# Two of the nine rows of a low part's subtraction moved from GpSimd to VectorE, in the fourth layer's convolution

## The edit

In the fourth layer (`TAIL` is 2 only if `fused`), GpSimd's subtraction covers rows 0 to 6 of a strip's nine, and a new VectorE instruction, `low_tail`, covers rows 7 and 8. It is issued for strip n + 3 behind the statistics of strip n, and has a semaphore of its own, `tail_done`, for which `below` and ScalarE's `normalise` now wait as well as for `lo_done`. The aggregate of an image's statistics is issued as before behind the last strip's statistics, ahead of the tail that follows there.

```diff
@@ conv16_phase
     CHAIN = 6
+    TAIL = 2 if fused else 0
+    BODY = UP_ROWS - TAIL
...
@@ scalar: normalise
                 act.wait_ge(lo_done, n + (N0 + 1))
+                if TAIL:
+                    act.wait_ge(tail_done, n + 1)
                 act.sem_inc(act_passed, 1)
...
@@ gpsimd: low
-                nc.gpsimd.tensor_tensor(inside(up[k][:, 1, :]), exact[k % 2][:, :, :], inside(up[k][:, 0, :]),
-                                        ALU.subtract).then_inc(lo_done, 1)
+                nc.gpsimd.tensor_tensor(inside(up[k][:, 1, :])[:, 0:BODY, :], exact[k % 2][:, 0:BODY, :],
+                                        inside(up[k][:, 0, :])[:, 0:BODY, :], ALU.subtract).then_inc(lo_done, 1)
...
@@ vector
+                dve.sem_inc(tail_done, 2)
...
+            def low_tail(b, s):
+
+                n, k = b * STRIPS + s, s % LB
+                dve.wait_ge(up_done, n * 2 + (N0 * 2 + 2))
+                nc.vector.tensor_tensor(inside(up[k][:, 1, :])[:, BODY:UP_ROWS, :], exact[k % 2][:, BODY:UP_ROWS, :],
+                                        inside(up[k][:, 0, :])[:, BODY:UP_ROWS, :], ALU.subtract).then_inc(tail_done, 1)
+
             def below(b, s):
 
                 n, k = b * STRIPS + s, s % LB
                 dve.wait_ge(lo_done, n + (N0 + 3))
+                if TAIL:
+                    dve.wait_ge(tail_done, n + 3)
...
+            def aggregate(b):
...
+
             def body(b, last):
                 after = None if last else dve.snap(b + 1)
                 for s in range(STRIPS):
...
                     finish(b, s)
...
+                    if s == STRIPS - 1:
+                        aggregate(b)
+                    n, s3, later = ahead(b, s, 3)
+                    if TAIL and not (last and later):
+                        low_tail(after if later else b, s3)
                 dve.wait_ge(stat_c, b + (Z + 1))
 
             for s in range(2):
+                if TAIL:
+                    low_tail(0, s)
                 below(0, s)
+            if TAIL:
+                low_tail(0, 2)
             strips(dve, body)
```

More of the change, by code:

```diff
@@ L100, in build @@
                               [one(f"stored{k}") for k in range(2)],
-                              *(one(name) for name in ("up_done", "lo_done", "whole", "edge_done",
+                              *(one(name) for name in ("up_done", "lo_done", "whole", "tail_done", "edge_done",
                                                        "shifted_hi", "pad_ready", "patched", "fixed", "stat_w", "stat_a",
@@ L796, in conv16_phase @@
         chain, to_group, from_group, to_act, from_act, mean_ready, rows_out = keep["group_sems"]
-        (loaded, old_loaded, tile_done, taken, stored, up_done, lo_done, whole, edge_done, shifted_hi, pad_ready,
+        (loaded, old_loaded, tile_done, taken, stored, up_done, lo_done, whole, tail_done, edge_done, shifted_hi, pad_ready,
          patched, fixed, stat_w, stat_a, stat_c) = keep["strip_sems"]
@@ L1116, in finish @@
                 ins.then_inc(stat_w, 1)
+            def aggregate(b):
+                dve.wait_ge(stat_w, b * STRIPS + (N0 + STRIPS))
+                dve.sem_inc(passed, 1)
+                nc.vector.bn_aggr(sample_mv[:, :], sample_stats[:, :, :, :].rearrange("p s n v -> p (s n v)")) \
+                    .then_inc(stat_a, 1)
+                dve.wait_ge(stat_a, b + (Z + 2))
+                nc.vector.tensor_scalar(keep["stats"][:, bass.ds(b, 1), :].rearrange("p n v -> p (n v)"),
+                                        sample_mv[:, :], 1.0, None, ALU.mult).then_inc(stat_c, 1)
             def body(b, last):
```

## What the kernel has to compute

```python
out = jnp.einsum('oi,bihw->bohw', proj_w[:, :, 0, 0], x) + proj_b[None, :, None, None]
h = jax.lax.conv_general_dilated(out, dw_w, window_strides=(1, 1), padding=((1, 1), (1, 1)),
        feature_group_count=C, dimension_numbers=('NCHW', 'OIHW', 'NCHW')) + dw_b[None, :, None, None]
mean, var = h.mean(axis=(0, 2, 3)), h.var(axis=(0, 2, 3))
h = (h - mean[None, :, None, None]) * jax.lax.rsqrt(var + BN_EPS)[None, :, None, None]
h = h * bn_g[None, :, None, None] + bn_b[None, :, None, None]
h = jax.nn.gelu(h, approximate=False)
offset = jnp.einsum('oc,bchw->bohw', off_w[:, :, 0, 0], h)
...
return _grid_sample_bilinear(x, grid)
```

## The kernel as it stood

| | before |
| --- | --- |
| median time | 10724.68 us |
| the profiled execution's own time | 10741.83 us |
| its span | 10740.0 us |
| PE busy | 9153.7 us (85%) |
| VectorE (DVE) busy | 8840.9 us (82%) |
| ScalarE (ACT) busy | 7365.0 us (69%) |
| GpSimd (POOL) busy | 5080.1 us (47%) |
| last matmul of the fourth layer's convolution starts | 8742.3 us |

### Its profile

How to read it: one execution, slowest core, us unless ns; L and a number is a source line. 1 busy time by engine, 2 the same in 40 slices (tenths; PEclk the granted TensorE clock), 3 DMA queues, 4 the chain that set the end, 5 groups by cost and what they waited for, 6 DMA issues and landing times. The chain is left out here.

```text
span 10740.0 us, 141906 instructions
## 1 busy us (share of the span) xinstructions
PE 9153.7 (85%) x47174; PEld 3972.1 (37%) x47174; DVE 8840.9 (82%) x8924; ACT 7365.0 (69%) x5265; POOL 5080.1 (47%) x1623
## 2 busy tenths in 40 slices
PE   0399997999899999999999999997699976666665
PEld 0133333555444444444444444442344432222222
DVE  8777777999768888888888888887677778888888
ACT  0377776999767777777777777775477765555555
POOL 2377775555422222222222222221355569999998
PEclk6699998999999999999999999998899997777777
DMA  9666665999826666666666666666888887777776
GB/s 365 240 228 228 228 229 191 297 297 293 230 79 194 204 212 210 206 213 209 206 214 207 206 216 206 206 217 208 242 254 255 254 269 272 274 273 274 273 272 228
DMA packets 780656, 2518.27 MB, mean 234 GB/s; under 512 B 68160, under 2 KB 464832, under 8 KB 596160
## 3 DMA queue, kind: packets, MB, share of 16 engines
q1 hardware_dynamic: 780608, 2517.68, 72.2%
HBM read 1575.79 MB, written 941.62 MB: 234 GB/s over the span
## 5 line engine op out<-in xcount | busy, mean ns | idle before, releaser
L1583 PE MATMUL ft_psb<-col_m,ft_zh 128*128 128x512 f16 x8192 | 2436.9, 379 | 0.0
L981 PE MATMUL l_ps<-l_up,l_w_hi 128*64 128x512 f16 x6144 | 1879.2, 381 | 172.3 <-DVE l_down L1084 94.7
L1641 POOL CAST ft_xh<-ft_raw 128x2048 f16<-128x2048 f32 x128 | 241.9, 1890 | 3470.7 <-DVE ft_raw L1738 3470.7
L981 PE MATMUL l_ps<-l_down,l_w_hi 128*64 128x512 f16 x6144 | 1882.1, 381 | 0.0
L1312 PE MATMUL sp_ps<-sp_h,sp_woff 128*128 128x512 f32 x2048 | 1229.3, 755 | 745.2 <-DVE sp_res L1368 737.4
L943 POOL TENSOR_TENSOR l_up<-l_exact,l_up 128x2304 f16<-128x2304 f32 x256 | 1137.2, 4442 | 1079.1 <-DVE l_down L1084 823.8
L1583 PE MATMUL ft_psb<-col_m,ft_zl 128*128 128x512 f16 x4096 | 1552.4, 379 | 0.0
L635 PE MATMUL l_ps<-l_pad,l_wt 128*64 128x512 f32 x6144 | 1320.7, 593 | 37.7 <-POOL l_pad L536 37.7
L1572 PE MATMUL ft_psa<-row_m,ft_xh 128*128 128x512 f16 x4096 | 1224.8, 381 | 48.4 <-DVE ft_zl L1732 31.0
L1732 DVE SCALAR_TENSOR_TENSOR ft_zl<-ft_psa,ft_zh 128x1024 f16<-128x1024 f32 x512 | 624.3, 1219 | 688.7 <-ACT ft_zh L1653 688.7
L981 PE MATMUL l_ps<-l_down,l_w_lo 128*64 128x512 f16 x3072 | 1168.0, 380 | 0.0
(11 more groups left out here) (287 smaller groups left out, 19779.7 us busy)
## 6 DMA issues: line engine op xcount, KB each, us to landing
x_dram<-l_res SPq DMA_DIRECT2D x256, 1024.0 KB, 4.7
ft_pair<-both_dram SPq DMA_DIRECT2D x256, 1024.0 KB, 7.8
l_raw<-x_dram SPq DMA_DIRECT2D x224, 864.0 KB, 8.3
l_raw<-in_xr SPq DMA_DIRECT2D x128, 1280.0 KB, 7.1
xs_raw<-in_xr SPq DMA_DIRECT2D x128, 1024.0 KB, 4.6
ft_raw<-x_dram SPq DMA_DIRECT2D x512, 256.0 KB, 8.1
both_dram<-ft_mg SPq DMA_DIRECT2D x512, 256.0 KB, 7.1
both_dram<-ft_an SPq DMA_DIRECT2D x512, 256.0 KB, 3.4
```

What stands on the lines that cost most here:

```text
L981: ins = nc.tensor.matmul(ps[half * HALF:(half + 1) * HALF, h, j, :], wts[:, half, kx, :], two[:, :, kx:kx + W], start=(kx == 0 and wts is ...
L1583: ins = nc.tensor.matmul(ps_b[:, i % 2, pc, :], z[i][:, wc, im * W + pc * P:im * W + (pc + 1) * P], col_m[:, half, wc, 1 - im:3 - im, :].r ...
```

## Measured

About level: a run takes 0.4% less time than it did.

The changed kernel takes 10677.52 us (median of 7 runs, 10673.9 to 10711.51) against 10724.68 us before (7 runs, 10719.75 to 10731.24): a ratio of 0.996, 95% interval 0.9949 to 0.997. That is 47 us less, where 83 us were forecast.

The account below looks back on a forecast made before the run. The GpSimd-VectorE ring paced 128 strips at 8.70 us; after the change ring, VectorE and TensorE lie at 7.7 to 8.0 us, taken as 8.05 us. Saving 0.65 us x 128 = 83 us: 10724.7 - 83 = 10642 us, range 10612 to 10685 us.

Parts of the forecast that it names:

- a ring: Fourth layer's convolution: GpSimd's low part, 4.48 us, then a 4.22 us wait for VectorE's copies; 8.70 us a strip, 7.70 us after.
- allowed TensorE up to 8.0 us: Fourth layer's convolution: TensorE, busy 92% of the time at granted clock 1.00, has at most 8.0 us of a strip.
- the size of the added work: VectorE's 512 more elements a strip, at about 1 ns an element from its additions: estimated 0.68 us.
- delays the next copies little: VectorE's tail stands behind the four statistics while GpSimd is still at its seven rows, so the next copies hardly wait.
- 8.05 us a strip: Strip time taken for the fourth layer's convolution, where three loops at 7.7 to 8.0 us meet; saving 0.65 us x 128.
- The forecast's way to the other side: VectorE's and GpSimd's subtractions follow each other: 8.38 us a strip, or 9.38 us and 10812 us if GpSimd stretches; slower 0.04.
- 0.3 to 0.5 us a strip for waits and for the end of the statistics together: Allowance on VectorE's 7.4 us a strip, for waits and the statistics' end between images, making 7.7 to 7.9 us.

## Review

### Why the prediction was right, and where it was not

**Forecast: a faster kernel, at 10642 us within 10612 to 10685 us.** It takes 10677.52 us: the direction and the range hold, the point is 35 us too low, and 47 us were saved instead of 83 us.

**Right: what paces the stage.** The forecast saw a ring in which GpSimd's subtraction and VectorE's copies follow each other, with TensorE close behind. With GpSimd's rows cut to seven and nothing put on VectorE (the low part of two rows left out), plain strips, those without extra work at an image's edge, fell from 8.45 us to 7.51 us, by all of the 0.94 us that GpSimd's instruction became shorter, and the kernel to 10624.7 us, where TensorE runs without a gap at a mean of 7.80 us a strip. The forecast had allowed TensorE up to 8.0 us.

**Right: the size of the added work.** The forecast put 512 elements at 0.68 us, from VectorE's shorter additions. The subtraction takes 0.70 us when GpSimd is idle.

**Wrong: that the subtraction runs while GpSimd is still at its seven rows and so "delays the next copies little".** This is the step that failed. The main cause of the measured outcome is that VectorE's subtraction is held until GpSimd's instruction ends, and then needs 0.55 us more: it lasts 1.65 us, not 0.70 us, in every plain strip. The next copies therefore start not behind GpSimd's end (3.47 us after its start) but behind the subtraction's (4.02 us), against 4.41 us before: 0.39 us of GpSimd's 0.94 us is kept. Adding VectorE's part alone, with GpSimd at nine rows, stretched it to 2.59 us and the kernel to 10792.33 us. Whether the two instructions overlapped by 0.81 us, 1.10 us or 2.04 us, 0.55 us of work was left when GpSimd ended: a slow-down by sharing would have left less, the longer they overlapped. Putting a one-operand statistics instruction of 0.68 us in its place, with the low part of the two rows left out, brought the kernel to 10636.24 us, 41 us less than with the subtraction. That this is only 6 us from the forecast is partly luck. The forecast took 8.05 us a strip, where that kernel's strips average 7.92 us. The hold costs 8.32 - 7.92 = 0.40 us a strip; 0.13 us of it was covered by a sum that was too high, and 0.27 us x 128 = 35 us was left as the miss.

The Trainium skill, "SBUF — State Buffer", section "SBUF: two separate sides", has VectorE and GpSimd contend for one port pair by an exclusive lock, kept for the whole instruction by whoever starts first, where VectorE's instruction is in a two-port mode, or has two SBUF inputs while GpSimd's reads SBUF. The traces agree: the subtraction ended 0.55 us behind GpSimd's end whether GpSimd took 3.47 us or 4.41 us. Which property of the subtraction matters stays open here. A one-operand statistics instruction was not held, but it also writes far less, and no run gave the subtraction itself a single operand. A second operand is not needed in every case either: the copy of statistics in the next paragraph has only one, and was held.

**Named, but not carried into the sum.** The forecast's way to the other side was that the two can't run beside each other, and it gave 8.38 us a strip for that if GpSimd doesn't stretch. The mean is 8.32 us. It was treated as a remote way to a slower kernel when it was the likely way to a smaller gain. The trace of the kernel before could have told. These are lines of its timelines, VectorE's and then GpSimd's:

```profile
8196.42 0.42 DVE L1099 TENSOR_TENSOR l_res<-l_res,l_last_row 128x256 f32<-128x256 f32 x1
...
8200.65 0.48 DVE L1130 TENSOR_SCALAR stats<-l_sample_mv 128x2 f32 x1
8201.76 1.23 DVE L1080 COPY l_down<-l_up 128x4128 f16<-128x4128 f16 x1 [0.62 <-DVE stats L1130]
```
```profile
8196.43 4.68 POOL L943 TENSOR_TENSOR l_up<-l_exact,l_up 128x2304 f16<-128x2304 f32 x1 [4.04 <-DVE l_down L1084]
```

The copy of an image's statistics, 128 x 2 elements, takes 0.48 us in 15 of the 16 images, and 0.17 us in the last image and everywhere in the changed kernel, where GpSimd is idle at that point. Here it ends at 8201.13 us, and GpSimd's instruction at 8201.11 us. And in the strips whose extra row is added on VectorE just before GpSimd's start, GpSimd's instruction takes 4.68 us instead of 4.41 us. The hold goes both ways.

**The image's last strip.** The forecast allowed 0.3 to 0.5 us a strip for waits and for the end of the statistics together. That strip went from 9.33 us to 9.09 us and gains less than the others. The aggregate already kept VectorE past GpSimd's end before the change: the copies began 5.33 us after GpSimd's start, and now begin 5.08 us after it, with the subtraction behind the aggregate. The strip is 9.09 us long with the one-operand instruction too, so this part has nothing to do with the hold. Over 128 strips the mean saving is 0.37 us, 47 us in all.

### What to carry to other kernels

Before work is moved from GpSimd to VectorE, or put on VectorE beside it, ask whether the two instructions can overlap; if they can't, the moved part costs nearly its full length behind GpSimd's end (0.55 us here, against 0.94 us taken off GpSimd), and little more than the difference in speed is gained. Where an operation's duration in a group is a mean, look at its minimum and median: separate levels (0.70, 1.37 and 1.65 us here) with a common end behind another engine's instruction point to a hold, not to slow work. When the two must alternate, split the rows so that GpSimd ends just as VectorE is free: four rows on VectorE, the only other split tried, gave 10649 us where two gave 10678 us.

### What the runs showed of the hardware

- VectorE's two-operand subtraction of 512 elements with a GpSimd subtraction under way: it ended 0.55 us behind GpSimd's end for overlaps of 0.81, 1.10 and 2.04 us, against 0.70 us by itself. About 0.15 us of it is over while it is held. With 1024 elements issued 0.15 us before GpSimd's end it took 1.24 us, as by itself (1.23 us).
- Held time is booked as busy time of the held instruction: VectorE's busy share of 97% (485.96 of 500 us) in the changed kernel holds 0.95 us of standing in each plain strip.
- Small instructions are held too, and with one operand: a copy of 128 x 2 elements by TENSOR_SCALAR on VectorE took 0.48 us in place of 0.17 us. A VectorE addition of 256 elements that started first made GpSimd's next instruction 4.68 us long in place of 4.41 us.
- VectorE's statistics instruction was not held: 0.68 us beside GpSimd, 0.69 us where GpSimd had ended.
- TensorE's granted clock was 1.00, its higher level, at every load of this stage between 8000 and 8500 us, from 435.88 us of 500 us busy (the kernel with VectorE's part alone) to 500.00 us.
